# A conditioned transformer block on one core: the row maxima of the first batch, taken from two sets of banks

## The chip, the cores and the metric

The kernel runs on one core of a Trainium2 chip. The metric is the device time of one execution in microseconds (us); the kernel before takes 617.66 us, the median of three timed runs (617.57 to 618.59).

## What is computed

The input x has 16 batches of 256 tokens of 256 features; a conditioning vector of 64 numbers per batch scales and shifts the norms. Everything is 32-bit. Cut to what matters:

```python
h = gamma1 * rmsnorm(x) + beta1              # gamma1, beta1 = t @ w.T, per batch
q, k, v = split(h @ W_q.T), split(h @ W_k.T), split(h @ W_v.T)      # 16 heads of 16
o = softmax(scale * q @ k.T) @ v
x = x + alpha1 * (o @ W_o.T)
h = gamma2 * rmsnorm(x) + beta2
x = x + alpha2 * (silu(h @ gate_w.T) * (h @ hidden_w.T) @ out_w.T + out_b)
out = (layernorm(x) * weight + bias + tanh(t @ lin_w.T + lin_b)) * weight + bias
```

## The kernel before

Five engines run programs of their own, written out by hand, that meet in semaphores. Two phases follow each other: attention for all batches (`phase1`), then the feed-forward part and the last norm (`phase2`). `phase1` is a software pipeline over steps i = -3 to 16. In step i the softmax scores, exponentials and weighted values are those of batch i; the row maxima are those of batch i + 1; norm, q and k are those of batch i + 3. Each step has eight slots u, one for each pair of heads. Steps -3, -2 and -1 fill the pipeline: step -1 has maxima of batch 0 but no softmax yet, and step 0 is the first with both.

Products are made of a high and a low part (fp32r each, three passes, L811), so that each operand is split: a copy in the high type, then a subtraction for the low part. For xn, the normed tokens, `both_parts` (L404 to L411) does both on GpSimd; for q and k ScalarE copies (L571, L579) and VectorE subtracts (L691). SyncE then writes qn and kn to a scratch in DRAM (`spread`, L279, L281) and reads them back as stacks of rows per head into qs and ks (`gather`, L289), in two halves of four slots.

A softmax needs the maximum of each row first. TensorE computes the scores of a slot into `mx`, two PSUM banks (`max_scores`, L992), and VectorE takes the maxima out of it (`maxima`, L672):

```python
if u >= 1:
    wait(pe, max_done[u - 1], b + 1)
```

After four slots VectorE repeats the maxima (L679), TensorE transposes them (`transposed_maxima`, L867) into `max_t`, VectorE splits them in two (`split_maxima`, L684, L686), and SyncE writes them as rows into qs (`load_maxima`, L303). The softmax scores (`softmax_scores`, L1034) take them as further rows of the product, into `st`, two other banks. Slots 0 to 3 need the first half of the maxima, slots 4 to 7 the second. For every batch the second half is transposed, split and loaded at the head of the next step (u = 0 in `dense`, L884, and in the step of VectorE, L730; L309 on SyncE).

SyncE's queue is in order: what stands behind a wait waits too. In each step it loads, in this order: second half of the maxima, alpha, x of batch i + 5, a piece of weights, gathers of half 0, first half of the maxima, qn, gathers of half 1, kn.

`keep_busy` (L836) issues matmuls of the identity into a bank nobody reads; one call is two instructions in the trace. It stands in the first step, before the first maxima and in three slots of step -1. `conditioning` (L650 on VectorE, L823 on TensorE) computes the rows that depend on the conditioning vector alone, in step -2; they use `st` as well, and are stored to DRAM (L355) at the end of SyncE's step -1.

Of the kernel before, what the change touches and what calls it, by code (L numbers as in the profile page):

```python
# [27 lines left out]
P = 128  # L28
# [32 lines left out]
def build(nc, a):  # L61
# [4 lines left out]
    with ctx:  # L66
# [167 lines left out]
        def scores(u, b):  # L234

            return mx if isinstance(b, int) and b == B - 1 and u % 2 else st

        def has_pair(i):

            return not isinstance(i, int) or i > -1  # L240
# [8 lines left out]
        def _(sp):  # L249
# [55 lines left out]

            def step(i, p):
                q = 1 - p
                if has(i):
                    load_maxima(1, i, p)  # L309
                if isinstance(i, int) and i == 0:  # L310

                    sp.wait_ge(crow_st, 16)
                    sp.wait_ge(attn_lo, 4)
                if has(i - 1):

                    wait(sp, y_scaled, i - 1)
                    apart(sp)
                    sp.dma_start(alpha[:, q, :], crow_dram[i - 1, ALPHA1].partition_broadcast(P)).then_inc(alpha_in[q], 16)
                if has(i + 5):

                    if has(i + 3):
                        wait(sp, sq_done, i + 4)
                        apart(sp)
                    load_x(i + 5, q)
                if splits_weights(i):

                    wait(sp, w_lo, i)
                    apart(sp)
                    sp.dma_start(w_stage[:, q, :], a["ffn_w"][i - WFIRST]).then_inc(w_in[q], 16)
                if has(i + 2):  # L330
                    stacks_free(0, i + 2)
                    gather(0, qs, q_out, 0, i + 2, p)
                    gather(1, ks, k_out, 0, i + 2, p)
                    if isinstance(i, int) and i == -2:
                        gather(0, qs, q_out, 1, i + 2, p)
                        gather(1, ks, k_out, 1, i + 2, p)
                if has(i + 1):
                    load_maxima(0, i + 1, q)
                if has(i + 3):

                    if has(i + 1):
                        for half in range(HALVES):
                            wait_dma(sp, qk_in[half], i + 1, q, GATHERS)
                            apart(sp)
                    spread(0, qn, q_split, q_out, i + 3, q)
                if has(i + 2) and not_second(i):
                    stacks_free(1, i + 2)
                    gather(0, qs, q_out, 1, i + 2, p)
                    gather(1, ks, k_out, 1, i + 2, p)
                if has(i + 3):  # L350
                    spread(1, kn, k_split, k_out, i + 3, q)
                if isinstance(i, int) and i == -1:

                    sp.wait_ge(cond_out, 6)
                    sp.dma_start(crow_dram, rows[:]).then_inc(crow_st, 16)  # L355

            phase1(sp, step)

# [17 lines left out]
        def _(pool):  # L376
# [27 lines left out]
            def both_parts(par, n, i):  # L404

                if has(i + 1):
                    wait(pool, v_ready, i + 2)
                wait(pool, xn_full_ready, n + 1)
                apart(pool)
                gp.tensor_copy(xn[:, par, 0, :, :], xn_full[:]).then_inc(xn_hi, 1)  # L410
                low_part(par, n)  # L411


            gp.memset(plain(qs[0][:]), 0.0).then_inc(stacks_zero, 1)
# [208 lines left out]
        def _(dve):  # L623
# [19 lines left out]
            dve.wait_ge(cond_mm, 1)  # L643
            ve.tensor_copy(cols[:, 0:2].rearrange("p n k b -> p (n k b)"), c_cols[:, 0:2 * KT * B]).then_inc(cond_out, 1)
            split_attn(1)
            ve.memset(plain(ks[1][:]), 0.0).then_inc(keys_zero, 1)
            split_attn(2)
            split_attn(3)
# [20 lines left out]
            def maxima(u, b):  # L669

                wait(dve, mx_ready[u], b + 1)
                ve.reduce_max(neg_max[:, u // HS, :, 0, u % HS, :], mx[:].rearrange("p e (t k) -> p e t k", t=TT),  # L672
                              AX.X, negate=True).then_inc(max_done[u], 1)

            def repeat_maxima(half, b):
# [36 lines left out]
            def step(i, p):  # L712
                for u in range(SLOTS):
                    if u == 1 and isinstance(i, int) and i == -2:
                        conditioning()
                    if u == 4 and has(i - 1):
                        divide(0, g_c, i)
                    if u == 6 and has(i - 1):
                        low_part(ot, g_c, ot_hi, ot_split, i)
                    if u == 7 and has(i + 3):  # L720
                        low_part(qn, g_b, q_hi, q_split, i + 4)
                    if has(i + 1):
                        maxima(u, i + 1)
                        if u % HS == HS - 1:
                            repeat_maxima(u // HS, i + 1)
                    if u == 0:
                        if has(i - 2):
                            add_up(i - 2, p)
                        if has(i):
                            split_maxima(1, i)  # L730
                    if u == 4:
                        if has(i - 1):
                            divide(1, g_a, i)
                        if has(i + 1):
                            split_maxima(0, i + 1)
                    if u == 7 and has(i + 3):
                        low_part(kn, g_a, k_hi, k_split, i + 4)
# [65 lines left out]
        def _(pe):  # L803
# [71 lines left out]
            def dense(u, i, p):  # L875
# [1 line left out]

                q = 1 - p
                if u == 0:
                    if has(i):  # L880

                        if not has(i - 1):
                            wait(pe, m_split[0], i + 1)
                        transposed_maxima(1, i)  # L884
                    if has_norm(i + 3):

# [61 lines left out]
                if u in EARLY_SLOTS and isinstance(i, int) and i == B:  # L948


                    pe.wait_ge(w_lo, WCH + 2)
                    for j in EARLY_SLOTS[u]:
                        hidden(j, 0, 0)
                if isinstance(i, int) and i == -FRONT and u == 0:
                    keep_busy(10)
                if isinstance(i, int) and i == -2:
                    if u == 1:
                        conditioning()
                    if u == 7:

                        pe.wait_ge(attn_lo, 4)
                        first_values(p)
                        keep_busy(14, mx[:, 0, :])
                if isinstance(i, int) and i == -1 and u in (1, 2, 3):
                    pe.wait_ge(v_done, 1)
                    keep_busy(3)

            def step(i, p):
                for u in range(SLOTS):
# [10 lines left out]
            def max_scores(u, b, par):  # L980
# [1 line left out]
                if u % HS == 0:  # L982
                    wait_dma(pe, qk_in[u // HS], b, par, GATHERS)

                if u >= 1:
                    wait(pe, max_done[u - 1], b + 1)
                else:
                    wait(pe, max_done[SLOTS - 1], b)
                for t in range(TT):
                    for e in range(2):  # L990
                        lo, hi = STK * e, STK * e + ROWS
                        op = te.matmul(mx[:, e, t * L:(t + 1) * L], qs[par][lo:hi, u, t * P:(t + 1) * P], ks[par][lo:hi, u, :],  # L992
                                       start=True, stop=True)
                op.then_inc(mx_ready[u], 1)

# [17 lines left out]
            def softmax_scores(u, b, par):  # L1013

                if isinstance(b, int) and b == 0 and u == 0:

                    pe.wait_ge(ones_in, 16 * 4)
                    pe.wait_ge(cond_out, 6)
                if u % HS == 0:
                    wait_dma(pe, m_in[u // HS], b, par, 2)  # L1020

# [105 lines left out]
```

## Time and profile before

| what | value |
|---|---|
| median of three timed runs | 617.66 us (617.57 to 618.59) |
| the profiled execution, its own time | 618.83 us |
| its span, first to last instruction | 617.0 us |
| its mean granted clock of TensorE | 0.989 |
| TensorE matmul busy | 595.1 us (96%) |
| VectorE busy | 441.2 us (71%) |
| ScalarE busy | 341.2 us (55%) |
| GpSimd busy | 301.2 us (49%) |
| DMA queue, share of 16 engines | 41.5% |

The profile is of one execution. Times in its rows are from the start of the span. In a timeline each row has start, length, engine, line, operation and tiles, and in brackets the idle time of the engine just before and what ended it. PE is TensorE, DVE VectorE, ACT ScalarE, POOL GpSimd, SPq SyncE's queue. Each row of a transfer on SPq shows its issue; its landing is told apart. The granted clock is a share of full speed.

### The profile page before, as it was taken

Reading aid. Unit: us, or ns where it says so; the run is one execution under the profiler, and the core shown is the slowest. Engines: PE = TensorE matmul, PEld = TensorE weight load, DVE = VectorE, ACT = ScalarE, POOL = GpSimd, SP = SyncE. Lnnn points to the kernel's source line nnn. Section 1 sums busy time; section 2 is a strip of 40 time slices with the busy share of each in tenths; the row PEclk is TensorE's granted clock in tenths of the full one; section 3 lists DMA queues with packets and bytes.
Section 4 is the critical chain, followed back from the end, with each engine's and each line's share of the span. In section 5 each row is a group of like instructions: output and inputs, shape, how many; then the busy total and the mean of one; then the engine's idle time right before and its main releaser. Section 6 shows DMA issues by size and latency. Waiting matters only on the chain.

```text
span 617.0 us, 14993 instructions
## 1 busy us (share of the span) xinstructions
PE 595.1 (96%) x5572; PEld 515.5 (84%) x5572; DVE 441.2 (71%) x808; ACT 341.2 (55%) x720; POOL 301.2 (49%) x371
## 2 busy tenths in 40 slices
PE   8878999999999999999989999999999999999993
PEld 8756777777777777777658999999999999999993
DVE  7585877888877887877763567767666766776764
ACT  3325767667767667777764454444544455444441
POOL 7222234334324334433301666777667766677743
PEclk9898999999999999999999999999999999999997
DMA  6966886767886777786311010011111111001110
GB/s 166 271 195 162 245 241 188 222 180 207 210 230 210 207 190 207 187 231 190 89 32 42 2 43 31 15 42 42 42 42 42 42 42 42 23 20 42 44 44 34
DMA packets 39659, 73.11 MB, mean 118 GB/s; under 512 B 4648, under 2 KB 17576, under 8 KB 39624
## 3 DMA queue, kind: packets, MB, share of 16 engines
q1 hardware_dynamic: 39624, 72.64, 41.5%
q8 instruction: 23, 0.38, 0.3%
q14 instruction: 12, 0.10, 0.1%
HBM read 42.60 MB, written 29.43 MB: 117 GB/s over the span
## 4 chain that ended last, share of the span: by engine, by line
PE 90%; DVE 4%; issue 1%; DMA 1%; SPq 1%; POOL 1%; ACT 1%; DVEq 0%; POOLq 0%; ACTq 0%
PE g L811 23%; PE mx L811 15%; PE st L811 14%; PE pv L1050 10%; PE st L1034 8%; PE pv L811 7%; PE mx L992 6%; DVE neg_max L672 3%; PE g L872 2%; PE g L846 2%; PE g L929 1%; PE pv L867 1%; PE g L836 1%; DMA qs<-nmt 1%; PE mx L836 1%
## 5 line engine op out<-in xcount | busy, mean ns | idle before, releaser
L672 DVE TENSOR_REDUCE neg_max<-mx 128x4 f32<-128x1024 f32 x128 | 156.4, 1222 | 52.8 <-PE mx L992 52.2
L521 ACT ACTIVATE prob<-st 128x1024 f32<-128x1024 f32 x124 | 127.1, 1025 | 83.9 <-PE st L1034 80.4
L453 POOL TENSOR_TENSOR qs<-prob,qs 128x256 fp32r<-128x256 f32 x128 | 104.9, 824 | 83.4 <-ACT qs L597 83.0
L597 ACT ACTIVATE qs<-prob 128x256 fp32r<-128x256 f32 x128 | 53.3, 416 | 125.6 <-DVE prob L753 125.6
L811 PE MATMUL st<-xn,w_ffn 128*128 128x256 f32 x768 | 100.9, 281 | 0.0
L811 PE MATMUL mx<-xn,w_ffn 128*128 128x256 f32 x768 | 99.9, 279 | 0.0
L811 PEld LDWEIGHTS mx<-xn,w_ffn 128*128 128x128 f32 x768 | 93.8, 188 | 0.4 <-issue 0.4
L811 PEld LDWEIGHTS st<-xn,w_ffn 128*128 128x128 f32 x768 | 93.7, 188 | 0.0
L1050 PE MATMUL pv<-prob,v 128*32 128x256 f32 x1024 | 68.6, 385 | 1.7 <-ACT pv_sb L528 1.7
L811 PE MATMUL pv<-w_ffn,qs 128*128 128x256 f32 x384 | 65.4, 278 | 1.0 <-POOL qs L453 1.0
L811 PE MATMUL g<-w_ffn,qs 128*128 128x256 f32 x384 | 65.0, 277 | 0.0
L1034 PE MATMUL st<-qs,ks 64*128 64x256 f32 x496 | 62.6, 331 | 2.3 <-DMA qs<-nmt 2.3
L422 POOL TENSOR_TENSOR x_sb<-x_sb,tmp 128x512 f32 (+1 forms) x16 | 20.6, 1290 | 89.3 <-DVE tmp L709 89.3
L811 PE MATMUL g<-xn,w_attn 128*128 128x256 f32 x384 | 62.4, 303 | 0.9 <-POOL xn L402 0.9
L992 PE MATMUL mx<-ks,qs 48*128 48x256 f32 x512 | 56.1, 296 | 5.0 <-DVE neg_max L672 4.9
L811 PEld LDWEIGHTS g<-xn,w_attn 128*128 128x128 f32 x384 | 51.6, 199 | 9.1 <-issue 5.6
L1034 PEld LDWEIGHTS st<-qs,ks 64*128 64x128 f32 x496 | 37.2, 185 | 25.1 <-ACT prob L521 7.1
L751 DVE SCALAR_TENSOR_TENSOR prob<-prob,mx 128x256 f32<-128x256 f32 x64 | 26.7, 418 | 42.3 <-ACT prob L605 42.1
L811 PEld LDWEIGHTS pv<-w_ffn,qs 128*128 128x128 f32 x384 | 53.8, 189 | 1.4 <-POOL qs L453 1.4
L811 PEld LDWEIGHTS g<-w_ffn,qs 128*128 128x128 f32 x384 | 53.5, 188 | 0.0
L992 PEld LDWEIGHTS mx<-ks,qs 48*128 48x128 f32 x512 | 39.7, 187 | 10.5 <-DVE neg_max L672 6.2
L751 DVE SCALAR_TENSOR_TENSOR prob<-prob,st 128x256 f32<-128x256 f32 x64 | 26.8, 418 | 30.1 <-ACT prob L605 30.1
(96 smaller groups left out, 885.3 us busy)
## 6 DMA issues: line engine op xcount, KB each, us to landing
qs<-qk_scratch SPq DMA_DIRECT2D x64, 192.0 KB, 4.4
ks<-qk_scratch SPq DMA_DIRECT2D x64, 192.0 KB, 5.0
qk_scratch<-qn SPq DMA_DIRECT2D x16, 512.0 KB, 2.8
qk_scratch<-kn SPq DMA_DIRECT2D x16, 512.0 KB, 5.6
crow<-cond_rows SPq DMA_DIRECT2D x16, 384.0 KB, 3.7
x_sb<-in_x SPq DMA_DIRECT2D x16, 256.0 KB, 4.7
qk_scratch<-qn SPq DMA_DIRECT2D x16, 256.0 KB, 3.5
qk_scratch<-kn SPq DMA_DIRECT2D x16, 256.0 KB, 6.0
```

Of the source, the lines that this page charges most:

```text
L422: gp.tensor_tensor(x_sb[:, b, :, :], x_sb[:, b, :, :], tmp[:], ALU.add).then_inc(x2_ready, 1)
L453: gp.tensor_tensor(h_lo[:, j, :], h_full[:, j, :], plain(h_hi[:, j, :]), ALU.subtract).then_inc(hl_done[j], 1)
L521: sc.activation(prob[:, k:k + 2, :, :].rearrange("p k t q -> p (k t q)"), scores(u, i)[:].rearrange("p e n -> p (e n)"), ACT.Exp, scale=SC ...
L597: sc.activation(h_hi[:, j, :], h_full[:, j, :], ACT.Copy).then_inc(hh_done[j], 1)
L672: ve.reduce_max(neg_max[:, u // HS, :, 0, u % HS, :], mx[:].rearrange("p e (t k) -> p e t k", t=TT), AX.X, negate=True).then_inc(max_done[ ...
L751: ve.scalar_tensor_tensor(ug[:, j % 4, :], th[:, j % 4, :], 1.0, gh[j % 4][:, 0:L], ALU.add, ALU.mult).then_inc(ug_cone[j], 1)
L811: op = te.matmul(out, lhs(l, k), rhs(r, k), start=start and k == 0 and n == 0, stop=stop and k == tiles - 1 and n == 2)
L836: te.matmul(junk[:, 0:P], ident[:], ident[:], start=True, stop=True)
L846: op = te.transpose(dst[:, k * L + t * P:k * L + (t + 1) * P], xs[:, t, k * P:(k + 1) * P], ident[:])
L992: op = te.matmul(mx[:, e, t * L:(t + 1) * L], qs[par][lo:hi, u, t * P:(t + 1) * P], ks[par][lo:hi, u, :], start=True, stop=True)
L1034: op = te.matmul(scores(u, b)[:, e, t * L:(t + 1) * L], ks[par][lo:hi, u, t * P:(t + 1) * P], qs[par][lo:hi, u, :], start=True, stop=True)
L1050: op = te.matmul(acc[32 * k:32 * (k + 1), :], v[par][:, t, h, :], prob[:, h % RING, t, :], start=t == 0, stop=t == TT - 1)
```

## The change

Six edits, all in the first steps:
- `banks(u, b)`: for batch 0 the odd slots use `st` for the maxima's scores, the even ones `mx` as before. TensorE waits in slot u for the maxima of slot u - 2; slot 1 waits for the conditioning's copies out of `st`, and the first softmax scores wait for the last maxima.
- The second half of batch 0's maxima is transposed (PE), split (DVE) and loaded (SP) in step -1 instead of step 0. On VectorE the split stands ahead of the low part of k, on SyncE the load ahead of kn.
- The store of the conditioning rows goes from the end of SyncE's step -1 to its head.
- The load of x of batch 3 goes behind the eight gathers of step -2.
- The low part of xn of batch 0 is made by VectorE, ahead of a memset of ks, no longer by GpSimd.
- `keep_busy` has 6 calls for 10 in step -3, 11 for 14 in step -2, 2 for 3 in each of three slots of step -1.

```diff
+        def banks(u, b):
+            return st if isinstance(b, int) and b == 0 and u % 2 else mx
...
             def step(i, p):
                 q = 1 - p
-                if has(i):
+                if isinstance(i, int) and i == -1:
+                    sp.wait_ge(cond_out, 6)
+                    sp.dma_start(crow_dram, rows[:]).then_inc(crow_st, 16)
+                if has(i) and not (isinstance(i, int) and i == 0):
                     load_maxima(1, i, p)
...
-                if has(i + 5):
+                if has(i + 5) and not (isinstance(i, int) and i == -2):
...
                     if isinstance(i, int) and i == -2:
                         gather(0, qs, q_out, 1, i + 2, p)
                         gather(1, ks, k_out, 1, i + 2, p)
+                        load_x(i + 5, q)
...
+                if isinstance(i, int) and i == -1:
+                    load_maxima(1, 0, q)
                 if has(i + 3):
                     spread(1, kn, k_split, k_out, i + 3, q)
-                if isinstance(i, int) and i == -1:
-                    sp.wait_ge(cond_out, 6)
-                    sp.dma_start(crow_dram, rows[:]).then_inc(crow_st, 16)
...
                 gp.tensor_copy(xn[:, par, 0, :, :], xn_full[:]).then_inc(xn_hi, 1)
-                low_part(par, n)
+                if not (isinstance(n, int) and n == 0):
+                    low_part(par, n)
...
             split_attn(1)
+            dve.wait_ge(xn_hi, 1)
+            ve.tensor_tensor(xn[:, 0, 1, :, :], xn_full[:], plain(xn[:, 0, 0, :, :]), ALU.subtract).then_inc(xn_ready, 1)
             ve.memset(plain(ks[1][:]), 0.0).then_inc(keys_zero, 1)
...
+                        if u == SLOTS - 1 and isinstance(i, int) and i == -1:
+                            split_maxima(1, 0)
...
-                        if has(i):
+                        if has(i) and not (isinstance(i, int) and i == 0):
                             split_maxima(1, i)
...
-                    if has(i):
-                        if not has(i - 1):
-                            wait(pe, m_split[0], i + 1)
+                    if has(i) and not (isinstance(i, int) and i == 0):
                         transposed_maxima(1, i)
...
+                if u == 7 and isinstance(i, int) and i == -1:
+                    pe.wait_ge(m_split[0], 1)
+                    transposed_maxima(1, 0)
                 if isinstance(i, int) and i == -FRONT and u == 0:
-                    keep_busy(10)
+                    keep_busy(6)
...
-                        keep_busy(14, mx[:, 0, :])
+                        keep_busy(11, mx[:, 0, :])
...
-                    keep_busy(3)
+                    keep_busy(2)
...
-                if u >= 1:
+                if isinstance(b, int) and b == 0:
+                    if u == 1:
+                        pe.wait_ge(cond_out, 5)
+                    if u >= 2:
+                        pe.wait_ge(max_done[u - 2], 1)
+                elif u >= 1:
                     wait(pe, max_done[u - 1], b + 1)
...
                     pe.wait_ge(cond_out, 6)
+                    pe.wait_ge(max_done[SLOTS - 1], 1)
```

TensorE in step -1, from the fourth slot to the first softmax scores (`mx` and `st` are pairs of banks, `pv` holds the transposed maxima, `g` the products of q and k). Before:

```order
L992 MATMUL mx<-ks,qs 128x256 x4
L867 MATMUL pv<-ident,neg_max 32x128
L811 MATMUL g<-xn,w_attn 128x256 x6
L992 MATMUL mx<-ks,qs 128x256 x4
L811 MATMUL g<-xn,w_attn 128x256 x6
L992 MATMUL mx<-ks,qs 128x256 x4
L811 MATMUL g<-xn,w_attn 128x256 x6
L992 MATMUL mx<-ks,qs 128x256 x4
L811 MATMUL g<-xn,w_attn 128x256 x6
L1034 MATMUL st<-qs,ks 128x256 x4
L992 MATMUL mx<-ks,qs 128x256 x4
L867 MATMUL pv<-ident,neg_max 32x128
```

Now:

```order
L1009 MATMUL mx<-ks,qs 128x256 x4
L879 MATMUL pv<-ident,neg_max 32x128
L823 MATMUL g<-xn,w_attn 128x256 x6
L1009 MATMUL st<-ks,qs 128x256 x4
L823 MATMUL g<-xn,w_attn 128x256 x6
L1009 MATMUL mx<-ks,qs 128x256 x4
L823 MATMUL g<-xn,w_attn 128x256 x6
L1009 MATMUL st<-ks,qs 128x256 x4
L823 MATMUL g<-xn,w_attn 128x256 x6
L879 MATMUL pv<-ident,neg_max 32x128
L1052 MATMUL st<-qs,ks 128x256 x4
L1009 MATMUL mx<-ks,qs 128x256 x4
```

The scores go to `mx` and `st` in turn, and the second transpose of maxima stands ahead of the first softmax scores instead of behind the first pair of step 0.

SyncE from the first half of batch 0's maxima (the first `qs<-nmt`) to the load of x of batch 5, the end of step -1 and the head of step 0. Before:

```order
L303 DMA qs<-nmt 2x8x128 x2
L279 DMA qk_scratch<-qn 128x2x512
L281 DMA qk_scratch<-qn 128x512
L289 DMA qs<-qk_scratch 48x1024 x2
L289 DMA ks<-qk_scratch 48x1024 x2
L279 DMA qk_scratch<-kn 128x2x512
L281 DMA qk_scratch<-kn 128x512
L355 DMA cond_rows<-pv_sb 16x1024
L303 DMA qs<-nmt 2x8x128 x2
L251 DMA x_sb<-in_x 128x2x256
```

Now:

```order
L307 DMA qs<-nmt 2x8x128 x2
L283 DMA qk_scratch<-qn 128x2x512
L285 DMA qk_scratch<-qn 128x512
L293 DMA qs<-qk_scratch 48x1024 x2
L293 DMA ks<-qk_scratch 48x1024 x2
L307 DMA qs<-nmt 2x8x128 x2
L283 DMA qk_scratch<-kn 128x2x512
L285 DMA qk_scratch<-kn 128x512
L255 DMA x_sb<-in_x 128x2x256
```

The second half of the maxima has moved ahead of both pieces of kn, and the store of the conditioning rows is gone from here.

## Rows read from the trace of the kernel before

**Rows 1.** The page: busy time of each engine; the chain by engine.

```profile
PE 595.1 (96%) x5572; PEld 515.5 (84%) x5572; DVE 441.2 (71%) x808; ACT 341.2 (55%) x720; POOL 301.2 (49%) x371
...
PE 90%; DVE 4%; issue 1%; DMA 1%; SPq 1%; POOL 1%; ACT 1%; DVEq 0%; POOLq 0%; ACTq 0%
```

**Rows 2.** The chain of waits, 0 to 100 us: start, length, what.

```profile
14.62 0.70 DVE qn L691
...
18.09 1.27 POOL xn L402
...
25.36 3.12 PE mx L836 x28
...
48.33 3.78 DMA qs<-nmt
```

**Rows 3.** Timeline of PE, steps -3 to 0.

```profile
7.78 4.47 PE L836 MATMUL g<-ident 128*128 128x128 f32 x20
11.90 3.41 PE L811 MATMUL g<-xn,w_attn 128*128 128x256 f32 x24
...
28.42 0.50 PE L992 MATMUL mx<-ks,qs 48*128 48x256 f32 x4
...
36.29 0.95 PE L811 MATMUL g<-xn,w_attn 128*128 128x256 f32 x6
...
42.61 0.50 PE L1034 MATMUL st<-qs,ks 64*128 64x256 f32 x4
...
52.16 0.50 PE L1034 MATMUL st<-qs,ks 64*128 64x256 f32 x4 [2.27 <-DMA qs<-nmt]
...
53.90 1.63 PE L811 MATMUL g<-xn,w_attn 128*128 128x256 f32 x6
...
61.01 0.96 PE L811 MATMUL g<-xn,w_attn 128*128 128x256 f32 x6
62.05 0.50 PE L1034 MATMUL st<-qs,ks 64*128 64x256 f32 x4
```

**Rows 4.** Timeline of DVE, steps -3 and -1.

```profile
9.94 1.76 DVE L646 MEMSET ks<- 128x2048 f32 x1 [0.38 <-issue]
...
13.08 0.69 DVE L637 TENSOR_TENSOR w_attn<-w_stage,w_attn 128x512 fp32r<-128x512 f32 x1
...
28.97 1.22 DVE L672 TENSOR_REDUCE neg_max<-mx 128x4 f32<-128x1024 f32 x1 [3.54 <-PE mx L992]
30.79 1.22 DVE L672 TENSOR_REDUCE neg_max<-mx 128x4 f32<-128x1024 f32 x1 [0.60 <-PE mx L992]
...
36.35 1.22 DVE L672 TENSOR_REDUCE neg_max<-mx 128x4 f32<-128x1024 f32 x1 [0.38 <-PE mx L992]
37.49 0.27 DVE L684 CAST max_hi<-pv 32x128 fp32r<-32x128 f32 x1
...
38.18 1.23 DVE L672 TENSOR_REDUCE neg_max<-mx 128x4 f32<-128x1024 f32 x1
...
41.15 0.68 DVE L691 TENSOR_TENSOR qn<-g,qn 128x512 fp32r<-128x512 f32 x1
```

**Rows 5.** Timeline of POOL, step -3.

```profile
9.29 0.74 POOL L410 CAST xn<-xn_full 128x512 fp32r<-128x512 f32 x1 [0.73 <-ACT xn_full L504]
```

**Rows 6.** SyncE's timeline (issues), then landings of issues at 44.3:45.3 and 21.45:21.9.

```profile
44.33 0.95 SPq L289 DMA_DIRECT2D ks<-qk_scratch  x2
...
47.25 1.69 SPq L303 DMA_DIRECT2D qs<-nmt  x2
...
ks<-qk_scratch SPq DMA_DIRECT2D x2, 192.0 KB, 5.0
...
ks<-qk_scratch SPq DMA_DIRECT2D x1, 192.0 KB, 6.1
```

**Rows 7.** Windows: length, PE, PEld, DVE, ACT, POOL busy; PEclk, DMA share, GB/s.

```profile
28.50:36.00 7.50, 5.30 (x40) 3.98 (x42) 5.07 (x5) 1.81 (x6) 3.80 (x5) 1.00 0.98 319
...
53.70:57.10 3.40, 3.40 (x21) 2.80 (x18) 1.45 (x4) 1.67 (x6) 1.92 (x3) 0.50 0.99 251
```

More of the change, by code:

```diff
@@ L671, in maxima @@
                 wait(dve, mx_ready[u], b + 1)
-                ve.reduce_max(neg_max[:, u // HS, :, 0, u % HS, :], mx[:].rearrange("p e (t k) -> p e t k", t=TT),
+                ve.reduce_max(neg_max[:, u // HS, :, 0, u % HS, :], banks(u, b)[:].rearrange("p e (t k) -> p e t k", t=TT),
                               AX.X, negate=True).then_inc(max_done[u], 1)
@@ L991, in max_scores @@
                         lo, hi = STK * e, STK * e + ROWS
-                        op = te.matmul(mx[:, e, t * L:(t + 1) * L], qs[par][lo:hi, u, t * P:(t + 1) * P], ks[par][lo:hi, u, :],
+                        op = te.matmul(banks(u, b)[:, e, t * L:(t + 1) * L], qs[par][lo:hi, u, t * P:(t + 1) * P], ks[par][lo:hi, u, :],
                                        start=True, stop=True)
```

## The prediction

> **What bounds the kernel now.** I read the page first: over the span TensorE is busy 96% and the chain that ended last lies 90% on it, with 4% on VectorE [rows 1]. That average says nothing of the first 60 us, which is where every edit lies, so I then read the chain of waits of that stretch: there it runs through VectorE, GpSimd and a DMA as well [rows 2]. Then the timelines of PE, DVE, POOL and SP side by side [rows 3 to 6], with the step borders put in from the order of the instructions: step -1 runs from the first maximum scores (28.42) to the first softmax scores (42.61), step 0 from there to 62.05 [rows 3].
>
> In step -1 VectorE reduces eight score tiles, 1.22 us each, all in one pair of banks. Between two reductions it is idle for 0.60 us: TensorE may write the next tile only when the last is read [rows 4]. So a pair needs 1.82 us (28.97 to 30.79), although TensorE's part is only 0.50 [rows 3, 4]. In step 0 TensorE then stands still from 49.9 to 52.16, 2.27 us, until the second half of batch 0's maxima has been written into qs [rows 3]; the chain has that transfer as 3.78 us behind its issue [rows 2]. After the stall the granted clock is 0.50 from 53.7 to 57.1, that is 1.2 in place of 2.4 GHz [rows 7], and six matmuls take 1.63 us where the same six take 0.96 at 61.01 [rows 3].
>
> The sum is made against the profiled execution, 618.83 us (span 617.0); the median of the three timed runs is 617.66, 1.2 lower. From the end of step 0 on the program is unchanged and bound by TensorE, so what step 0 ends earlier, the kernel ends earlier.
>
> **The change part by part.**
>
> *Low part of batch 0 on VectorE, four fill calls fewer.* GpSimd's cast ends at 9.29 + 0.74 = 10.03 [rows 5]; a VectorE subtraction of this shape takes 0.69 [rows 4], so the low part is there at about 10.8. The first product can start then and not at 11.90, behind the fill [rows 3], whose four calls (8 of the 20 instructions in 4.47 us) were worth 1.8 us. It gains nothing, since VectorE is late next: the memset of ks, at 9.94 before, starts at 10.8 or, with the gap of 0.4 that memsets show ahead of them, 11.1. The work from it to the end of the last weight split took 13.77 - 9.94 = 3.83 [rows 4] and now ends at 14.6 to 15.0. The low part of q of batch 0, at 14.62 on the chain [rows 2], is thus late by 0 to 0.4: **+0.35**. The next product still waits for GpSimd's low part of batch 1 [rows 2], which is not moved.
>
> *Three fill calls fewer before step -1.* 28 instructions take 3.12 us [rows 2], so six are worth **-0.67**. This holds if what the first scores need is in qs and ks: the last gather of half 0 was issued at 21.5 and took 6.1, so it lands at 27.6 [rows 6]. With both terms TensorE arrives at 28.1. x of batch 3, 256 KB, now goes behind these gathers and not ahead of them, which can only help them. Its reader, the squares of batch 3, has until the transposes of batch 3 in step 0. Without that margin of 0.5 the edit would be worth nothing.
>
> *Maxima from two sets of banks.* TensorE can write tile u+1 while u is read, so VectorE sets the pace. From a reduction's start to the next instruction that had not to wait are 1.14 us (36.35 to 37.49) [rows 4]; with no overlap 1.22 + 0.04. I take 1.2. Step -1 is then 0.55 (first scores to first reduction) + 8 x 1.2 + 0.2 (first repeat) + 0.69 (the split of half 0, 37.49 to 38.18) + 0.68 (low part of q) [rows 4] + about 0.4 (second repeat and the way to TensorE's transpose of it, which now stands ahead of step 0) = 12.1 us, where it had 42.61 - 28.42 = 14.19 [rows 3]: **-2.1**, with 11.6 and 12.6 as ends. TensorE's own work there is some 10 us: eight tiles at 0.50, four products at 0.95 [rows 3] and about 2 of transposes and fill. So step 0 starts at 40.2, and at its fifth pair TensorE arrives at 49.9 - 2.4 = 47.5.
>
> *Second half of the maxima issued in step -1, conditioning store ahead.* On SP the store and the two pieces of kn stood before this load. Now only the gathers of half 1 of batch 1 do, whose issue follows the low part of q. That moves from 41.15 [rows 4] to 28.65 + 7 x 1.2 + 0.89 = 37.9, 3.2 earlier. The gathers' issue ends at 45.28 - 3.2 = 42.1 [rows 6]; the split of half 1 is ready at about 41.1. From the first issue of this load (47.25 [rows 6]) to its landing (48.33 + 3.78 = 52.11 [rows 2]) were 4.86 us, so it lands at 47.0, half a microsecond ahead of TensorE. The gathers themselves, 5.0 from issue [rows 6], land at 44.8 + 5.0 - 3.2 = 46.6. The stall goes: **-2.27**. The low part of k waits behind the split on VectorE now; TensorE asks for it only after the second pair of step 0. The store waits for rows that have long been written, and its reader comes in step 0.
>
> *Clock.* With no stall, the 3.4 us at half clock after it [rows 7] go: matmuls took 1.63 for 0.96, so 3.4 x (1 - 0.96/1.63) = **-1.4**. But step -1 now has less fill (two calls for three, three times), and TensorE has nothing to do from its last product (about 38) until the second repeat, some 2 us. The nearest row is the stall of 2.27, which was followed by half clock. I take it that the clock falls here too; at the start of step 0 TensorE partly waits for VectorE anyway, so I charge under half of 1.4: **+0.6**, with 0 and 1.4 as ends.
>
> The Trainium skill, "TensorE: Matmul & The Clock Gate", section on HAM oscillation, says that waits between groups of matmuls throttle the array again, so that the next group starts cold. By that rule taken alone all 1.4 would come back and the sum would be 0.8 less of a gain; the stall and the clock behind it agree with it.
>
> Sum: 0.35 - 0.67 - 2.1 - 2.27 - 1.4 + 0.6 = **-5.5 us**: 613.3 for an execution like the profiled one, and on the scale of the median **612.2**. With all terms at their ends 610.5 to 613.6.
>
> **The rivals.**
> - *The load still comes late.* The margin is 0.5 us, and DMA is busy 0.98 to 0.99 in the stretches [rows 7]. If the maxima land 2 us later, a stall of 1.5 remains, and some of the half clock: 614.6. For it: the gathers straight ahead of it are the same. Against it: the two pieces of kn and the store no longer stand between, and at 38 us the earlier gathers have landed.
> - *The clock falls more than once.* Less fill in three places, and a wait of over a microsecond after the first product, whose matmuls come earlier while VectorE's part does not. If a second stretch of 1.4 at half clock stands on the path, with the first at its upper end: 612.2 + 0.8 + 1.4 = 614.4. For it: the stall's example [rows 7]. Against it: 0.60 of idle in each pair did not lower it from 28.5 to 36 (1.00) [rows 7]. The rule named above speaks for this rival.
> - *The transfers are the bound.* With DMA at 0.98 [rows 7], the gathers of batch 1 might arrive when they did, and step 0 would start and end as before: 617.5. Against it: 42.61 was set by VectorE's pairs, not by a transfer.
> - *Slower.* TensorE never gets its full clock in the front: with four fill calls fewer there is a hole ahead of the first product. Rows give 0.224 us for a fill instruction before it (20 in 4.47 [rows 3]) and 0.111 later (28 in 3.12 [rows 2]). If half clock stays until step 0's middle, 12 matmuls of the values and 22 of fill cost 34 x 0.11 = 3.8; in step -1 four products 0.67 more each, eight tiles about 0.35 more each, less 2 us that TensorE waits: 3.5; the first half of step 0 about 3. Then 10 us stand against 6.1 of gain: 621.5. It decides only if the clock stays low for all of 11 to 47 us; half of it gives about 616.5.
>
> **How the numbers follow.** The forecast has 0.60, the late load 0.15, the second fall of the clock 0.13, transfers as bound 0.06, slower 0.06. A measurement of this kernel can tell about 0.2% (1.2 us) from no change, so the first three are all faster: 0.88; 0.06 the same, 0.06 slower. The range reaches from the forecast's best sum, 610.5, to 615.3, past the second and third case.
>
> **What would show it.** In the trace of the changed kernel: reductions of step -1 at a pace of about 1.2 us; the first softmax scores at about 40; no wait for the maxima of batch 0 at the fifth pair, which starts at about 47.5; step 1 at about 56.5; the granted clock at 1.00 from 50 to 57, and perhaps 0.50 for a stretch at 40. It is wrong if reductions still stand 1.8 apart, if a wait for that load is left, or if half clock covers more than two stretches after 19 us.

## The result, and the profile after

The changed kernel takes 615.51 us, the median of 20 runs (612.48 to 618.63), beside 619.18 us for the kernel before in 20 runs (617.57 to 623.18). The ratio is 0.9939 with a 95% interval of 0.9923 to 0.9956: 0.6% faster, some 3.7 us, where 5.5 had been forecast. The median lies just above the range, which ended at 615.3. The forecast of 612.2 was counted from 617.66, the median of three executions; the 20 have 619.18, so 1.5 of the 3.3 us between forecast and result is where the count began, and 1.8 is the change. Two executions of some 933 us, one of the kernel before and one of half alone below, had a mean granted clock of 0.56, and the ratios leave them out. The profiled execution has a span of 613.3 us, against 617.0, so its 3.7 us can be followed row by row.

From the page of the changed kernel, busy time of each engine and the chain by engine, answering to [rows 1]:

```profile
PE 592.2 (97%) x5552; PEld 511.6 (83%) x5552; DVE 441.5 (72%) x809; ACT 341.4 (56%) x720; POOL 300.4 (49%) x370
...
PE 91%; DVE 5%; issue 1%; POOL 1%; ACT 1%; DMA 0%; DVEq 0%; POOLq 0%; ACTq 0%
```

The timeline of PE of the changed kernel, the rows that answer to [rows 3]:

```profile
10.76 2.99 PE L823 MATMUL g<-xn,w_attn 128*128 128x256 f32 x24 [0.27 <-DVE xn L655]
16.38 0.64 PE L858 MATMUL g<-ident,xs 128*128 128x128 f32 x4 [2.63 <-DVE qn L701]
...
18.40 1.03 PE L841 MATMUL st<-prob,cond 64*16 64x256 f32 x2
...
21.07 4.50 PE L823 MATMUL g<-xn,w_attn 128*128 128x256 f32 x24
...
29.36 0.50 PE L1009 MATMUL mx<-ks,qs 48*128 48x256 f32 x4
...
41.09 0.27 PE L879 MATMUL pv<-ident,neg_max 128*32 128x128 f32 x1 [1.22 <-DVE neg_max L689]
41.33 0.50 PE L1052 MATMUL st<-qs,ks 64*128 64x256 f32 x4
...
47.55 0.50 PE L1052 MATMUL st<-qs,ks 64*128 64x256 f32 x4
...
49.26 0.50 PE L1052 MATMUL st<-qs,ks 64*128 64x256 f32 x4 [0.82 <-ACT prob L529]
...
51.33 0.95 PE L823 MATMUL g<-xn,w_attn 128*128 128x256 f32 x6
...
53.84 0.50 PE L1052 MATMUL st<-qs,ks 64*128 64x256 f32 x4
...
58.31 0.51 PE L1052 MATMUL st<-qs,ks 64*128 64x256 f32 x4
```

Four stretches are to be read from it. To the first scores of the maxima TensorE now needs 29.36 us instead of 28.42: 0.94 **more**. Step -1 takes 41.33 - 29.36 = 11.97 instead of 14.19: 2.22 less. From there to the fifth pair of step 0 (49.26) 7.93 pass instead of 9.55: 1.62 less. From the fifth pair to step 1 (58.31) 9.05 instead of 9.89: 0.84 less. Together 3.74 less, the whole difference of the spans; the rest of the program has kept its pace.

In the first stretch the product starts at 10.76, 1.14 us earlier, and then TensorE waits 2.63 us for the low part of q. The timelines of DVE and POOL of the changed kernel in step -3, answering to [rows 4, 5], show why:

```profile
10.02 0.69 DVE L655 TENSOR_TENSOR xn<-xn_full,xn 128x512 fp32r<-128x512 f32 x1 [0.50 <-POOL xn L417]
11.09 1.76 DVE L656 MEMSET ks<- 128x2048 f32 x1 [0.38 <-issue]
12.77 0.36 DVE L643 CAST w_attn<-w_stage 128x512 fp32r<-128x512 f32 x1
13.16 1.40 DVE L645 TENSOR_TENSOR w_attn<-w_stage,w_attn 128x512 fp32r<-128x512 f32 x1
...
15.55 0.68 DVE L701 TENSOR_TENSOR qn<-g,qn 128x512 fp32r<-128x512 f32 x1
```

```profile
11.72 2.30 POOL L404 TENSOR_TENSOR xs<-x_sb,rstd 128x512 f32<-128x512 f32 x1 [0.18 <-POOL rstd L401]
```

The memset starts at 11.09 as forecast (10.8 to 11.1), but a subtraction of 0.69 takes 1.40 while GpSimd's xs, which now comes earlier, takes 2.30. The low part of q starts at 15.55 and not by 15.0. In step -1 the pace is as forecast; the timeline of DVE there:

```profile
29.91 1.23 DVE L682 TENSOR_REDUCE neg_max<-mx 128x4 f32<-128x1024 f32 x1 [2.92 <-PE mx L1009]
31.05 1.22 DVE L682 TENSOR_REDUCE neg_max<-st 128x4 f32<-128x1024 f32 x1
32.18 1.22 DVE L682 TENSOR_REDUCE neg_max<-mx 128x4 f32<-128x1024 f32 x1
```

These first reductions follow each other by 1.13 to 1.14 us, where it was 1.82 before. The windows of the changed kernel, columns as in [rows 7]:

```profile
17.40:24.30 6.90, 6.90 (x27) 4.91 (x27) 4.45 (x11) 2.16 (x8) 3.79 (x5) 0.51 0.95 301
28.50:36.00 7.50, 6.72 (x54) 5.19 (x54) 5.96 (x7) 1.93 (x6) 3.81 (x5) 1.00 1.02 334
41.00:48.00 7.00, 6.23 (x63) 4.46 (x63) 4.80 (x6) 4.47 (x6) 1.77 (x2) 1.00 1.01 307
50.00:57.00 7.00, 6.99 (x77) 4.83 (x79) 4.93 (x7) 4.49 (x9) 1.92 (x3) 1.00 0.41 88
```

Half clock covers 17.4 to 24.3, ahead of where I had looked for it, and the conditioning's matmuls and the second product lie in it. The kernel before has half clock in this stretch too, which the prediction did not count; its second product, and the same window of its trace:

```profile
19.40 4.61 PE L811 MATMUL g<-xn,w_attn 128*128 128x256 f32 x24 [0.92 <-POOL xn L402]
```

```profile
17.40:24.30 6.90, 5.98 (x34) 5.18 (x33) 5.55 (x12) 1.83 (x7) 3.94 (x5) 0.75 1.02 301
```

A mean of 0.75 is half clock for half of these 6.9 us, from 19.6 to 23.0; the second product took 4.61 there and takes 4.50 now. In the changed kernel, at 41 to 48, where I had charged 0.6, and at 50 to 57 the clock is full.

### The profile page after: what moved, and what is told of

The parts are those of the page before. It is cut to its first block, busy times and chain, and to the rows that moved or that the text cites. A ratio compares the mean times of both kernels' runs of the same rounds, so it can differ in the third digit from the quotient of the medians.

```text
span 613.3 us, 14953 instructions
## 1 busy us (share of the span) xinstructions
PE 592.2 (97%) x5552; PEld 511.6 (83%) x5552; DVE 441.5 (72%) x809; ACT 341.4 (56%) x720; POOL 300.4 (49%) x370
## 3 DMA queue, kind: packets, MB, share of 16 engines
q1 hardware_dynamic: 39624, 72.64, 41.4%
## 4 chain that ended last, share of the span: by engine, by line
PE 91%; DVE 5%; issue 1%; POOL 1%; ACT 1%; DMA 0%; DVEq 0%; POOLq 0%; ACTq 0%
PE g L823 23%; PE mx L823 15%; PE st L823 14%; PE pv L1068 10%; PE st L1052 8%; PE pv L823 7%; PE mx L1009 6%; DVE neg_max L682 2%; PE g L884 2%; PE g L858 2%; PE g L938 1%; PE pv L879 1%; DMA x_sb<-in_x 0%; PE mx L848 0%; DVE w_attn L645 0%
## 5 line engine op out<-in xcount | busy, mean ns | idle before, releaser
L682 DVE TENSOR_REDUCE neg_max<-mx 128x4 f32<-128x1024 f32 x124 | 151.5, 1222 | 47.6 <-PE mx L1009 47.1
L823 PE MATMUL g<-xn,w_attn 128*128 128x256 f32 x384 | 60.9, 298 | 0.3 <-DVE xn L655 0.3
L823 PEld LDWEIGHTS g<-xn,w_attn 128*128 128x128 f32 x384 | 50.1, 194 | 9.0 <-issue 5.4
L1009 PE MATMUL mx<-ks,qs 48*128 48x256 f32 x496 | 53.9, 294 | 1.5 <-DVE neg_max L682 1.4
L1068 PEld LDWEIGHTS pv<-prob,v 128*32 128x32 f32 x1024 | 26.9, 109 | 21.3 <-ACT prob L529 2.1
```

Of the source, the lines that this page charges most:

```text
L682: ve.reduce_max(neg_max[:, u // HS, :, 0, u % HS, :], banks(u, b)[:].rearrange("p e (t k) -> p e t k", t=TT), AX.X, negate=True).then_inc( ...
L823: op = te.matmul(out, lhs(l, k), rhs(r, k), start=start and k == 0 and n == 0, stop=stop and k == tiles - 1 and n == 2)
L1009: op = te.matmul(banks(u, b)[:, e, t * L:(t + 1) * L], qs[par][lo:hi, u, t * P:(t + 1) * P], ks[par][lo:hi, u, :], start=True, stop=True)
L1068: op = te.matmul(acc[32 * k:32 * (k + 1), :], v[par][:, t, h, :], prob[:, h % RING, t, :], start=t == 0, stop=t == TT - 1)
```

## The experiments

Start in us of five marks on TensorE, from the one profile of each kernel, and the ratio to the kernel before with its 95% interval, each kernel timed in 6 to 29 runs. With the first step as before, the first product started at 11.54 to 11.90 (13.06 in half alone), so some tenths between two rows are no effect of an edit:

| kernel | second product | first maxima's scores | step 0 | fifth pair | step 1 | ratio |
|---|---|---|---|---|---|---|
| before | 19.40 | 28.42 | 42.61 | 52.16 | 62.05 | 1 |
| changed | 21.07 | 29.36 | 41.33 | 49.26 | 58.31 | 0.9939 (0.9923 to 0.9956) |
| front back | 18.81 | 28.29 | 40.26 | 48.18 | 57.24 | 0.992 (0.9903 to 0.9937) |
| fill 10 | 21.17 | 29.48 | 41.45 | 51.31 | 60.37 | 0.9972 (0.9951 to 0.9993) |
| front alone | 21.53 | 30.03 | 47.22 | 57.39 | 66.45 | 1.0044 (1.0028 to 1.0059) |
| banks alone | 18.86 | 29.07 | 40.83 | 49.78 | 58.48 | 0.9953 (0.9934 to 0.9973) |
| half alone | 20.19 | 28.83 | 44.11 | 52.08 | 61.15 | 0.9965 (0.9937 to 0.9992) |
| splits later | 18.24 | 27.68 | 39.63 | 47.57 | 56.63 | 0.9924 (0.9893 to 0.9954) |
| x back | 21.60 | 29.53 | 41.49 | 49.43 | 58.47 | 0.9934 (0.9909 to 0.996) |
| splits later, fill | 18.35 | 25.71 | 38.29 | 48.11 | 57.17 | 0.9903 (0.9868 to 0.9938) |
| splits later, more fill | 19.59 | 26.48 | 38.83 | 46.38 | 55.43 | 0.9887 (0.9853 to 0.992) |
| front back, fill | 19.54 | 27.11 | 39.94 | 48.83 | 57.88 | 0.9928 (0.9902 to 0.9955) |

### The front of the program

*Front back*: the changed kernel with the first step as it was.

```diff
-                if not (isinstance(n, int) and n == 0):
-                    low_part(par, n)
+                low_part(par, n)
...
-            dve.wait_ge(xn_hi, 1)
-            ve.tensor_tensor(xn[:, 0, 1, :, :], xn_full[:], plain(xn[:, 0, 0, :, :]), ALU.subtract).then_inc(xn_ready, 1)
...
-                    keep_busy(6)
+                    keep_busy(10)
```

> The changed kernel with the low part of batch 0's xn made by GpSimd again and 10 fill calls in step -3. Theory A (the front lost time because VectorE's queue got longer and TensorE, waiting for it, fell to half clock): the low part of q starts at about 14.6 instead of 15.55, the second product at about 19.4 instead of 21.07, the first maxima's scores at 27.7 to 28.1 instead of 29.36, and the kernel is 1.3 to 1.6 us faster than the changed one, about 0.991 of the kernel before. Theory B (the later x of batch 3 and the other queue order cost it): the first maxima's scores stay at about 29.4, no gain.

The low part of q starts at 13.86, the second product at 18.81; both are earlier than expected. The first maxima's scores come at 28.29, 1.07 earlier than in the changed kernel, and step 1 comes 1.07 earlier too. The median is 613.92, 1.6 below. The intervals of the two ratios overlap; the rows decide for the first half of theory A, that VectorE's longer queue lost time. Its second half, that TensorE's wait for VectorE made the clock fall, they do not bear out; PE's timeline, then the window:

```profile
14.84 0.66 PE L855 MATMUL g<-ident,xs 128*128 128x128 f32 x4 [0.29 <-POOL xs L404]
...
18.81 5.49 PE L820 MATMUL g<-xn,w_attn 128*128 128x256 f32 x24 [0.93 <-POOL xn L409]
```

```profile
17.60:24.60 7.00, 6.07 (x29) 5.79 (x28) 4.85 (x11) 1.22 (x3) 3.61 (x4) 0.51 0.85 245
```

The wait of 2.63 is gone, the longest until then is 0.29, and the clock falls all the same at 17.8, while the conditioning's matmuls still run. It stays low to 24.6 and stretches the second product to 5.49 us.

*Fill 10*: the changed kernel with `keep_busy(10)` for `keep_busy(6)` alone.

> The changed kernel with 10 fill calls in step -3 instead of 6; the low part stays on VectorE. Theory A in its first half (VectorE's queue alone delays): the low part of q still starts at about 15.5, the transposes at 16.4, but TensorE idles only 1 us ahead of them; if that keeps the clock, conditioning takes 2.5 us instead of 4.2 and the second product starts at about 20.2. Rival C (the missing fill alone is the cause): the second product is back at 19.4. If the clock falls all the same, 21.1 stays and fill does not matter.

The last case holds: the fill does not matter there. The second product is at 21.17, behind 2.13 us of waiting for VectorE, and half clock lies on it all the same. Rival C is out. Something else came with this run, in its windows:

```profile
17.70:24.50 6.80, 6.80 (x26) 4.81 (x26) 4.34 (x11) 2.16 (x8) 3.79 (x5) 0.50 0.96 298
41.70:48.20 6.50, 6.50 (x38) 5.50 (x38) 3.39 (x5) 2.96 (x4) 0.35 (x1) 0.50 0.99 285
```

There was a second fall, at the start of step 0. From the second product to 41.4 its rows repeat those of the changed kernel within 0.15 us, with the same wait of 1.22 ahead of the second transpose; there the clock stayed full, here it did not, and the fifth pair comes 2.05 us later.

*Front alone*: the kernel before with the low part on VectorE and 6 fill calls.

> The kernel before with two edits alone: low part of batch 0's xn on VectorE, 6 fill calls in step -3. Theory A: second product at about 21.1 instead of 19.40, first maxima's scores at about 30.1 instead of 28.42, the kernel 1.2 to 1.7 us slower than before (1.002 to 1.003). Theory B: no slower than before.

Slower, 1.0044, more than expected: the second product is at 21.53 and the first maxima's scores 1.61 us late. In this run half clock also lay on most of step -1 and step 0:

```profile
34.20:54.40 20.20, 20.20 (x98) 16.73 (x98) 12.38 (x16) 4.15 (x6) 2.65 (x5) 0.50 0.54 160
```

TensorE was busy all through it and the clock still did not rise. This profile is of the slowest of the twelve timed executions (623.86 us; the median is 621.67), with a mean granted clock of 0.975. Six of the twelve have 0.974 to 0.979 and the others 0.985 to 0.989, so a long half clock is no single case here, though the mean does not say where it lay.

*Splits later*: the changed kernel, with two things moved behind the low parts of q and k on VectorE that nobody waits for so early.

```diff
-            split_attn(2)
-            split_attn(3)
...
                 if isinstance(i, int) and i == -FRONT:
+                    split_attn(2)
+                    split_attn(3)
                     for par in range(2):
```

> The changed kernel with VectorE's splits of the weights of v and of the output moved behind the low parts of q and k of batch 0. Theory A (VectorE's queue is what delays the front): low part of q at 12.9 to 13.3 instead of 15.55, second product at 18.0 to 18.9 instead of 21.07, first maxima's scores at 26.5 to 28.0 instead of 29.36, 1.5 to 2.5 us faster than the changed kernel, about 0.990 of before. Rival (gathers bound the front): first maxima's scores stay at 29 because the gathers land no earlier.

The rows are as theory A had them; the timeline of DVE and of PE:

```profile
13.21 0.69 DVE L699 TENSOR_TENSOR qn<-g,qn 128x512 fp32r<-128x512 f32 x1 [0.21 <-ACT qn L579]
```

```profile
18.24 5.49 PE L823 MATMUL g<-xn,w_attn 128*128 128x256 f32 x24 [1.18 <-POOL xn L409]
...
27.68 0.50 PE L1009 MATMUL mx<-ks,qs 48*128 48x256 f32 x4
```

With VectorE's queue out of the way the low part of q is 2.34 us earlier than in the changed kernel, and step 1 1.68 us earlier. Half clock lies on the second product here as well, which takes 5.49 us. The timed gain over the changed kernel is not clear of noise.

*x back*: the load of x of batch 3 where it was (`if has(i + 5):`, and the new `load_x` removed).

> The changed kernel with the load of x of batch 3 ahead of the gathers of step -2 again. Theory A: nothing of the front hangs on it, first maxima's scores at 29.4 and 0.994 of before, as the changed kernel. Rival B: the place of this load cost or gave time, 0.5 us or more either way.

No difference, as expected: the first maxima's scores are 0.17 and step 1 is 0.16 later than in the changed kernel, and the interval covers the changed kernel's ratio.

### Step -1 and step 0

*Banks alone*: the kernel before with `banks` and its waits, nothing else.

> The kernel before with the two sets of banks alone: step -1 from the first maxima's scores to the first softmax scores takes about 12 us instead of 14.19. The load of the second half of the maxima stays behind kn and the store, so a wait for it stays at the fifth pair of step 0 (about 2 us, and half clock after it): the kernel 2 to 2.5 us faster than before (about 0.996). If the queue of SyncE sets the load by itself, the wait grows and less than 1 us is gained.

Step -1 takes 11.76 us. A wait of the old size is left, and half clock does not follow it; PE's timeline, then the windows:

```profile
46.59 0.50 PE L1044 MATMUL st<-qs,ks 64*128 64x256 f32 x4
...
49.78 0.50 PE L1044 MATMUL st<-qs,ks 64*128 64x256 f32 x4 [2.29 <-DMA qs<-nmt]
```

```profile
50.00:57.00 7.00, 7.00 (x79) 4.83 (x79) 4.92 (x6) 4.63 (x9) 1.92 (x3) 1.00 0.60 157
```

So the stall of 2.27 was no sure price of 1.4 more. The ratio, 0.9953, is a little better than expected. To step 1 this profile gains 3.57 us: 2.43 in step -1, 0.60 to the fifth pair and 1.19 behind it, where no half clock lay, less 0.65 ahead of step -1.

That loss of 0.65 is telling, since nothing was changed there. The second product of this run:

```profile
18.86 5.49 PE L815 MATMUL g<-xn,w_attn 128*128 128x256 f32 x24 [0.92 <-POOL xn L406]
```

The clock fell at 18.0 and stayed at half to 24.8, twice as long as in the profile of the kernel before, and the first maxima's scores came at 29.07 instead of 28.42.

*Half alone*: the kernel before with the second half of the maxima in step -1 and the store moved.

```diff
+                if u == 7 and isinstance(i, int) and i == -1:
+                    pe.wait_ge(m_split[0], 1)
+                    transposed_maxima(1, 0)
...
+                        if u == SLOTS - 1 and isinstance(i, int) and i == -1:
+                            split_maxima(1, 0)
...
+                if isinstance(i, int) and i == -1:
+                    load_maxima(1, 0, q)
                 if has(i + 3):
                     spread(1, kn, k_split, k_out, i + 3, q)
```

> The kernel before with one edit alone: the second half of batch 0's maxima transposed, split and loaded in step -1, the conditioning store ahead. Theory D (step 0 is limited at its fifth pair by ScalarE's exponential of the fourth, 1.71 us from pair to pair, once the load is in time; and step 0 now starts behind the second repeat and transpose): step 0 starts at 43.5 to 43.8 instead of 42.61, the fifth pair follows the fourth by 1.71 us instead of 3.17, at about 51.5 instead of 52.16; with the half clock after the stall gone 1 to 2 us faster than before (0.997 to 0.998). My first account (the stall of 2.27 goes whole, and 1.4 of half clock): 3.7 us faster (0.994).

Its first product began late in this run (13.06), so only stretches compare. Step -1 is 15.28 us, 1.1 longer, since the second transpose now stands in it. Then the fourth and fifth pair:

```profile
50.37 0.50 PE L1038 MATMUL st<-qs,ks 64*128 64x256 f32 x4
...
52.08 0.51 PE L1038 MATMUL st<-qs,ks 64*128 64x256 f32 x4 [0.82 <-ACT prob L523]
```

1.71 us apart, to the hundredth what the changed kernel has (47.55 to 49.26), and what front back and x back have. The wait for the load is gone and one for ScalarE's exponential of the fourth pair stands there. Theory D holds, and my first account of this term falls. The ratio, 0.9965 with an interval down to 0.9937, would not have told the two apart; the rows do.

### What the clock costs, and a version without the loss

*Splits later, fill*: four `keep_busy` calls behind the conditioning as well. *Splits later, more fill*: these, and fill in the two waits of step -1.

```diff
                     if u == 1:
                         conditioning()
+                        keep_busy(4)
...
                 if u == 4:
+                    if isinstance(i, int) and i == -1:
+                        keep_busy(3)
                     if has(i + 1):
...
                 if u == 7 and isinstance(i, int) and i == -1:
+                    keep_busy(5)
                     pe.wait_ge(m_split[0], 1)
```

> The kernel with the later splits plus four fill calls behind the conditioning in step -2. If the fall of the clock before the second product comes of TensorE's idle time there, the second product takes about 3.0 us instead of 4.5 to 5.5 and the first maxima's scores come up to 1.5 us earlier than with the later splits alone, if the gathers have landed; 0.988 of before. If the fill does not keep the clock, it changes nothing or costs up to 0.9 us.

The second product takes 3.10 us instead of 5.49 and the first maxima's scores come at 25.71, 1.97 earlier than without the fill and held up by the gathers for only 0.41. But TensorE's waits of 1.22 and 0.57 us ahead of step 0 were followed by half clock, the first of them as long as in the changed kernel, where the clock stayed full; the windows of this run:

```profile
17.00:24.00 7.00, 6.84 (x57) 6.62 (x57) 6.57 (x14) 2.88 (x8) 3.32 (x4) 1.00 0.91 316
38.20:45.00 6.80, 6.71 (x36) 5.73 (x38) 3.26 (x4) 2.96 (x4) 0.23 (x1) 0.50 1.03 280
```

Step 0 to its fifth pair took 9.82 us, and in this profile more went again than was won: step 1 is at 57.17, behind the 56.63 without the fill.

> The changed kernel with the splits of the weights of v and of the output behind the low parts, four fill calls behind the conditioning (both as in the run before), and three fill calls ahead of the first transpose of maxima and five ahead of the second in step -1, where TensorE waits 0.8 and 1.2 us. If the half clock at 38 to 45 us of the run before came of these waits, it is gone: step 0 starts at about 37.7, its fifth pair at 45.6, step 1 at 54.7 instead of 58.3; about 0.987 of before. If the fill does not keep the clock, half clock stays somewhere from 36 to 46 and the result is that of the run before, 0.990.

With fill in those two waits there is no half clock left in the front, and PE's timeline shows the marks 2 to 3 us ahead of the changed kernel's:

```profile
38.83 0.51 PE L1056 MATMUL st<-qs,ks 64*128 64x256 f32 x4 [0.35 <-DMA qs<-nmt]
...
46.38 0.50 PE L1056 MATMUL st<-qs,ks 64*128 64x256 f32 x4 [0.82 <-ACT prob L529]
```

```profile
16.00:24.00 8.00, 7.90 (x61) 6.77 (x61) 7.61 (x14) 3.26 (x10) 4.38 (x5) 1.00 0.93 314
36.00:46.00 10.00, 8.84 (x83) 6.61 (x81) 7.13 (x11) 5.86 (x8) 1.89 (x2) 1.00 0.98 278
```

It is 0.7 to 1.1 later than expected, as the run began later (first product 11.44) and the load of the first half of the maxima is now the last to arrive (0.35). At 612.26 us, 0.9887, it has the best median and ratio of all kernels here; its interval ends just below where the changed kernel's begins. The full clock is no luck of one profile: the mean granted clock of its six timed executions is 0.993 to 0.995, that of the changed kernel's twenty 0.978 to 0.991.

*Front back, fill*: the front as before, with the same fill.

> The changed kernel with the low part on GpSimd and 10 fill calls again, plus the same fill behind the conditioning and in step -1. Theory A: the second product at 18.8 to 19.4, now in 3.0 us instead of 5.5; the first maxima's scores are then set by the landing of the gathers, at 26.5 to 27.5 instead of 28.3; 0.5 to 1.5 us faster than the same without fill, about 0.990. If fill behind the conditioning does not keep the clock, 28.3 stays.

This is a miss in the time: 0.9928, no better than without the fill. The first maxima's scores do come at 27.11, within what was expected and 1.18 earlier than in front back. But the clock fell at 17.9 all the same, and the fill itself then ran at half clock, 2.03 us for what takes 1.16 in the run above, so that it delayed the product behind it by 0.7. Ahead of step 0 TensorE then waited 0.82 for the load of the maxima, and the clock fell again at 41.8.

## Why the prediction was wrong, by its steps

By stretches, forecast and measured: ahead of step -1, -0.32 and +0.94; step -1, -2.1 and -2.22; from there to the fifth pair, -1.67 and -1.62; the rest of step 0, -1.4 and -0.84. So 1.26 of the 1.75 us that are missing lie ahead of step -1.

- *Low part on VectorE, forecast +0.35.* This is the step that failed. It named the right engine, VectorE, as the one that is late next, but took every row there at its length in the trace before. The low part of q was late by 0.93 (15.55 for 14.62), as a subtraction met GpSimd's xs and took 1.40 for 0.69; worked out without these 0.71 it is late by 0.22. The Trainium skill, "SBUF — State Buffer", section on who interferes with whom, says that a VectorE instruction with two SBUF inputs contends with a GpSimd instruction that reads SBUF. The subtraction agrees with it. That xs took 2.30 is not explained by it alone: at its 1.23 of before it would have ended at 12.95, ahead of the subtraction's start at 13.16. I had not asked what GpSimd does with the time that the edit gives it, and the trace before held such a meeting; its DVE and POOL:

```profile
5.95 1.41 DVE L637 TENSOR_TENSOR w_attn<-w_stage,w_attn 128x512 fp32r<-128x512 f32 x1
```

```profile
5.69 1.12 POOL L397 TENSOR_TENSOR xs<-x_sb,rstd 128x512 f32<-128x512 f32 x1 [0.18 <-POOL rstd L394]
```

- *The same step, on TensorE.* It idled 2.63 us ahead of the transposes of batch 1, which began 0.92 late. The conditioning behind them ran at half clock from 17.4, so that from the transposes to the second product 4.69 us passed instead of 3.94, and that product started 1.67 late, not 0.35. Beside front back, which has the first step as before and half clock as well, the step costs 1.07 at the first maxima's scores; front alone shows it by itself as slower, 1.0044. The fill ahead of step -1 was worth its 0.67: 22 instructions took 2.62 us, where 28 had taken 3.29. That leaves 0.54 of the +0.94, by which front back, too, falls short of the kernel before with less fill. Its half clock there is twice as long, as in banks alone, where nothing was changed; so this part is most likely not of the edit, but of a profile before that had a short half clock.
- I had a second fall of the clock among the rivals, with 0.13, and had put its place in words there, after the first product, behind a wait. The place was right. That the wait was the cause is not shown: front back and banks alone had the fall without it.
- *Two sets of banks, forecast -2.1.* Measured -2.22, at 11.97 us where 12.1 was worked out. This step was right.
- *Stall, forecast -2.27.* The load came in time, but behind it ScalarE's exponentials held the fifth pair: 1.71 us from pair to pair where 3.17 had been (48.99 to 52.16 in the trace before), so 1.46 was to be had. The term was mis-sized by 0.8; to ask what is late next was the question, and I asked it of VectorE and of the load alone. That the stretch came out as forecast is luck: the 0.6 that I had charged there for the clock did not come either.
- *Clock, forecast -1.4 and +0.6.* Where half clock had lain, 1.34 of the 1.4 came: from the product of six behind the fifth pair to the seventh pair 2.51 us pass (51.33 to 53.84), and before it was 3.85 (53.90 to 57.75). But 0.33 more passes between the fifth pair and that product, and 0.17 more behind the seventh pair, so that the second half of step 0 became 0.84 shorter. In banks alone, with full clock, it is 8.70 us and not 9.05. No half clock lay on the start of step 0 in the profiled execution; it did in fill 10, in splits later with fill and in front back with fill. The rule of the Trainium skill, "TensorE: Matmul & The Clock Gate", section on HAM oscillation, that waits throttle the array again, is told there for longer waits than these. Here it held as a risk: behind the same wait of 1.22 the clock stayed at 1.00 in the changed kernel and fell to 0.50 in fill 10. The seventh pair in PE's timeline before:

```profile
57.75 0.51 PE L1034 MATMUL st<-qs,ks 64*128 64x256 f32 x4
```

- Of the rivals, the late load and the transfers as bound did not come: the fifth pair waits for ScalarE, and step 0 starts and ends earlier than before. The slower case was not the changed kernel's; front alone is slower, with 20 us of half clock, but these began at 34.2, behind a stretch at full clock, and not at a hole ahead of the first product.
- *The sum.* Its ends follow from the terms' own ends only to some tenths: these give 610.7 to 613.5, where 610.5 to 613.6 was written.

What stays open is what made the clock fall between 17 and 18 us in most of these profiles, and what decides, at the same waits, whether it falls later. One profile of a kernel shows one draw of it.

## What to carry to other kernels

Work that is moved from one engine to another also sets free the first one, and what that one then does early can meet the moved work; so place both timelines over each other after the move, and look in the trace before for a row that has grown where the two engines met. When a stall is to go, read the spacing that the next releaser allows (here 1.71 us from exponential to exponential) and count only the difference. Fill that looks like waste may hold up the clock for the product behind it (3.10 us for 5.49 in splits later), but fill that meets a clock that has already fallen costs time (2.03 us for 1.16): fill only in time that TensorE waits anyway, and look at the granted clock of every wait, as speed won ahead of a wait without fill can be lost behind it. Before a difference of the clock is charged to an edit, find a run that left that stretch alone.

## What the runs showed of the hardware

- Kernels with waits of the same size had the clock fall or not: a wait of 2.27 us before a fall to 0.50 in the kernel before, one of 2.29 with 1.00 behind it in banks alone. The 29 executions of the kernel before beside front back took 616.39 to 623.67 us; the fastest had a mean granted clock of 0.992, the slowest 0.975.
- The clock also fell without a wait of note: in front back at 17.8 and in banks alone at 18.0, with no wait of TensorE above 0.29 us since the first product began at 11.54 and 11.62, while the transposes and the conditioning's matmuls ran.
- In front alone TensorE was busy for all of 20.2 us at a granted clock of 0.50, with fill, scores and products; being busy did not by itself bring the full clock back.
- A VectorE subtraction of 128x512 took 1.40 or 1.41 in place of 0.69 us where it began while GpSimd's multiplication xs ran: in the changed kernel, x back, fill 10 and front alone, and at 5.95 in the kernel before. Begun ahead of xs, at 13.08 in the kernel before with xs at 13.44, it took 0.69. The multiplication took 2.30 in the first two and 1.12 to 1.24 in the others.
